# Transposes for nobody in TensorE's waits, in a macaron transformer block

### What is the reference?

```python
x = x + 0.5 * _L0_ffn_ref(_layernorm(x), ...)
x = x + _L0_attn_ref(_layernorm(x), ...)
x = x + 0.5 * _L0_ffn_ref(_layernorm(x), ...)

def _L0_attn_ref(...):       # 8 heads of 32
    q, k, v = (hidden_states @ W + b, each reshaped to (b, n, g, h))
    scores = jnp.einsum('bngh,bmgh->bnmg', q, k) / scale
    ctx = jnp.einsum('bnmg,bmgh->bngh', softmax(scores), v)

def _L0_ffn_ref(...):        # 16 heads of 16, 8 experts, latent of 64
    h = _rmsnorm(x, gamma1)
    q = (h @ Wq + bq).reshape(b, t, H, HD)
    kv = ((h @ Wdown + bdown) @ Wup + bup).reshape(b, t, H, 2 * HD)
    k, v = jnp.split(kv, 2, axis=-1)
    att = softmax(jnp.einsum('bthd,btgd->bthg', q, k) / sqrt(HD))   # heads of one token
    out = jnp.einsum('bthg,btgd->bthd', att, v).reshape(b, t, D)
    x = x + (out @ Wo + bo)
    h2 = _rmsnorm(x, gamma2)
    gate = softmax(h2 @ Wg + bg)
    return x + jnp.einsum('btd,edf,bte->btf', h2, We, gate)
```

### What does the change do?

Before it starts its order, TensorE now waits for the identity and transposes it 16 times into bank 0. Four pieces of the order get such transposes ahead of their own waits: 16, 10, 12 and 8 of them; the 12 come behind a wait for the last exponentials of attention, which read bank 0. Nothing reads what the transposes write.

```diff
+        def turn_nothing(e, times):
+
+            for n in range(times):
+                e.transpose(psum[:, 0, n % 4 * P:(n % 4 + 1) * P], ident[:, :], ident[:, :])
+
         def pe_program(e):
+            e.wait_ge(s_const, 1)
+            turn_nothing(e, 16)
             for piece in orders["PE"]:
                 name, k = piece[0], piece[1]
                 s = k % B
+                if piece == ("scores", 0):
+
+                    turn_nothing(e, 16)
+                elif piece == ("kv", 0, 1):
+                    turn_nothing(e, 10)
+                elif piece == ("q", B, 1):
+
+                    e.wait_ge(a_exp, halves - 1)
+                    turn_nothing(e, 12)
+                elif piece == ("values", units - 1):
+                    turn_nothing(e, 8)
                 for count in before.get(piece, ()):
                     e.wait_ge(*count)
```

### What did one profiled run look like?

One profiled execution on the slowest core, in us unless ns is written; L12 is line 12 of the kernel. 1 busy time (PEld: TensorE's weight loads), 2 busy tenths in 40 slices (PEclk: granted clock), 3 DMA queues, 4 the chain that ended last, 5 costly groups with the idle time before them and its releaser, 6 DMA issues.

```text
span 1038.6 us, 28227 instructions
## 1 busy us (share of the span) xinstructions
PE 985.5 (95%) x11232; PEld 774.3 (75%) x11232; DVE 814.7 (78%) x1236; ACT 675.4 (65%) x1411; POOL 767.3 (74%) x789
## 2 busy tenths in 40 slices
PE   6789999999999989999999999878999999999998
PEld 5678888888888766666667667556888788888886
DVE  6767887787776469999999999997877776776754
ACT  5766575575775457778778777676775665755742
POOL 7867796686784549899899898997676775866734
PEclk9899999999999999999999999999999999999999
DMA  6210000000000000000000000000000000000001
GB/s 206 72 43 1 2 2 1 3 2 1 2 2 2 1 1 2 2 2 2 2 2 2 2 2 2 2 1 3 2 22 1 22 2 22 22 2 22 22 2 41
DMA packets 7854, 14.20 MB, mean 14 GB/s; under 512 B 1833, under 2 KB 5548, under 8 KB 7726
## 3 DMA queue, kind: packets, MB, share of 16 engines
q1 hardware_dynamic: 7726, 12.41, 3.5%
HBM read 8.21 MB, written 4.19 MB: 12 GB/s over the span
## 4 chain that ended last, share of the span: by engine, by line
PE 83%; DVE 8%; issue 4%; POOL 3%; ACT 1%; DMA 0%; SPq 0%; DVEq 0%; POOLq 0%; ACTq 0%
PE psum L492 55%; PE psum L875 5%; PE psum L885 4%; PE psum L901 4%; PE psum L665 3%; PE psum L676 3%; DVE late L1178 3%; DVE oT L1172 3%; PE psum L786 2%; PE psum L777 1%; PE psum L767 1%; PE psum L801 1%; PE psum L727 1%; POOL kvx L1566 1%; DVE hT L1164 1%
## 5 line engine op out<-in xcount | busy, mean ns | idle before, releaser
L492 PE MATMUL psum<-we,h 128*128 128x512 f32 x1536 | 394.9, 402 | 0.0
L492 PEld LDWEIGHTS psum<-we,h 128*128 128x128 f32 x1536 | 278.5, 189 | 59.2
L1146 DVE SCALAR_TENSOR_TENSOR X<-psum,gate,X 128x256 f32<-128x256 f32 x260 | 125.2, 481 | 60.2 <-PE psum L492 50.3
L1524 POOL TENSOR_TENSOR late<-late 128x512 f32<-128x512 f32 x63 | 81.3, 1290 | 121.0 <-ACT late L1320 121.0
L1382 ACT ACTIVATE kvx<-psum 128x1024 f32<-128x1024 f32 x126 | 129.0, 1025 | 62.3 <-PE psum L885 60.7
L1172 DVE TENSOR_REDUCE oT<-psum 128x128 fp32r<-128x1024 f32 x128 | 154.6, 1219 | 14.8 <-PE psum L875 14.5
L1320 ACT ACTIVATE late<-psum,gate 128x256 f32<-128x256 f32 x252 | 104.5, 465 | 89.3 <-PE psum L492 54.4
L1178 DVE TENSOR_REDUCE late<-kvx 128x256 f32<-128x2048 f32 x63 | 143.4, 2276 | 0.2 <-POOL late L1566 0.2
L1566 POOL TENSOR_TENSOR kvx<-kvx,late 128x2048 f32<-128x2048 f32 x32 | 125.1, 3908 | 16.5 <-ACT late L1389 16.4
L1566 POOL TENSOR_TENSOR late<-kvx,late 128x2048 f32<-128x2048 f32 x31 | 121.7, 3927 | 19.8 <-ACT late L1389 19.8
L1241 ACT ACTIVATE kvx<-kvcs,mask 128x512 f32<-128x512 f32 x132 | 86.2, 728 | 26.7 <-DVE kvcs L1046 25.4
(11 more groups left out here) (169 smaller groups left out, 1957.0 us busy)
## 6 DMA issues: line engine op xcount, KB each, us to landing
X<-in_L_attn_hidden_states SPq DMA_DIRECT2D x8, 512.0 KB, 5.5
out<-X SPq DMA_DIRECT2D x7, 512.0 KB, 2.6
X<-in_L_ffn_We SPq DMA_DIRECT2D x2, 1024.0 KB, 10.8
out<-X SPq DMA_DIRECT2D x1, 384.0 KB, 2.3
kvx<-in_L_ffn_Wq SPq DMA_DIRECT2D x1, 256.0 KB, 3.3
kvx<-in_L_ffn_Wup SPq DMA_DIRECT2D x2, 128.0 KB, 3.3
kvx<-in_L_ffn_Wo SPq DMA_DIRECT2D x1, 256.0 KB, 4.3
X<-in_L_attn_Wk SPq DMA_DIRECT2D x1, 256.0 KB, 2.8
```

The source lines that it names most:

```text
L492: ins = e.matmul(out_ap, l, r, start=(n == 0), stop=(n == len(terms) - 1))
L1146: e.scalar_tensor_tensor(out=xi, in0=psum[:, u % 3, w * D:(w + 1) * D], scalar=gate[k % 2][:, i, 2 * n + w:2 * n + w + 1], in1=xi, op0=ALU ...
L1524: own.step(e.tensor_tensor(y[:, 0:2, :], y[:, 0:2, :], y[:, 2:4, :], ALU.add))
```

### How long did it take before?

| what | value |
|---|---|
| median of 3 runs | 1037.88 us (1037.39 to 1037.90) |
| the profiled execution | 1040.44 us, span 1038.6 us, granted clock 0.993 |
| TensorE busy | 985.5 us (95%) |
| VectorE busy | 814.7 us (78%) |
| ScalarE busy | 675.4 us (65%) |
| GpSimd busy | 767.3 us (74%) |
| chain that ended last, by engine | PE 83%, DVE 8%, issue 4%, POOL 3%, ACT 1% |

### What did the forecast say?

TensorE was taken to bound most of the kernel, with the change acting in its waits. The terms summed as 1037.9 - 2.0 - 0.3 - 0.9 + 0.1 = 1034.8 us, range 1031.9 to 1037.6.

### Did it help?

The edit hardly moved the run time (-0.2%).

| | before | after |
|---|---|---|
| median of 20 runs each | 1038.26 us (1037.27 to 1041.08) | 1036.53 us (1034.49 to 1038.77) |
| ratio, 95% interval | | 0.998 [0.9973, 0.9987] |
| profiled execution | 1040.44 us, span 1038.6 us, clock 0.993 | 1037.63 us, span 1035.2 us, clock 0.992 |

What follows compares the result with a forecast made beforehand.

Steps and rivals of the forecast that it cites:

- The opening: Kernel start: sixteen early transposes leave TensorE fast for gamma rows, first tokens' transposes and products behind; 2.0 us net gained.
- The first scores: Second and third filler, around the scores at 24.28 us: half clock costs TensorE some 2 us, GpSimd is busy; 0.3 us gained.
- The seam: Attention's handover to the second FFN: queries of 2.90 us halve at full speed, other engines are full; 0.9 us gained.
- The last filler: Eight transposes ahead of the last values need about 0.9 us where TensorE waits 0.46 us; 0.1 us lost.

Runs made afterwards that it cites:

- The control: 16 matmuls of one row and one column in place of the 16 opening transposes, nothing else of the change, against before: 1042.24 us, ratio 1.0049.

### Why was the prediction right in direction and too large in size?

The forecast was 1034.8 us, 3.1 us below before; measured were 1.7 us (20 runs, ratio 0.998 [0.9973, 0.9987]) and 1.5 us again on another occasion (0.9985 [0.9977, 0.9994]). The time lies in the forecast range.

**Main cause.** The gain comes from the 26 transposes around the first scores, which keep TensorE's clock at its upper level (2.4 GHz) in the work behind them. With the sixteen opening transposes alone the kernel took 1039.94 us against 1038.61 of before; with these 26 added it took 1036.46 us against 1037.94, as much as the whole change (1036.45). Before, the clock was at half (1.2 GHz) in 25 to 30 us. In the five traces with the 26 transposes it was full there or nearly (0.96 or more), and the queries of the second job came 1.03 to 2.59 us sooner. The clock over all runs says the same: on average 0.9943 to 0.9984 of full speed in the kernels with the 26, 0.9915 and 0.9917 before, 0.9886 with the opening alone. Without the opening the 26 measured 0.5 us alone and 0.9 us with the seam's fillers, neither clear of the noise; that they are the main part then rests on the traces and the clock. How 1.0 us and more of lead becomes 1.5 us at the end in one of these kernels and 0.5 us in another is not reconstructed.

**The opening, forecast 2.0 us: mis-sized, and not the source of the gain.** That early transposes can take the slow phase on themselves was right: in one trace the gamma rows fell from 4.18 to 2.23 us. The step that failed was to count this, and fast transposes behind it, as gain on the path. First, it does not happen every time: in three of five traces with these sixteen the gamma rows took 4.18 us all the same. Two of the three are of fast kernels, the whole change (that execution took 1036.52 us) and the opening with the first scores (1036.54 us), and each lies at its kernel's median. So the gain was there without the fast gamma rows. Second, where it does happen, the first tokens' transposes wait for an input that GpSimd normalises from 8.38 us on, whatever the gamma rows do. TensorE stood still for 1.91 us in front of them, the granted clock fell to half (0.55 in 10 to 15 us), and they took 2.22 us for eight, as slow as before (1.97). With the opening alone the first scores stood 0.89 us sooner, not 2.0. Third, the lead did not last: the execution of the changed kernel with fast gamma rows was 1.34 us ahead of the one without at the first scores and 0.73 us behind it at 51 us, since the half clock came back in it at 45 us.

With the opening alone the kernel even lost 1.3 us, so the forecast owes its right direction in the main to a term of 0.3 us and not to the one of 2.0 us: that part is luck. What the opening adds to the rest is open: by the medians 0.6 us (1036.45 against 1037.01 us without it), with intervals that overlap and no step in the traces that shows how. That the opening is on the path to the end is shown from the other side: when tiny matmuls pushed it back by 3.3 us, the kernel took 4.3 us more.

**The first scores, forecast 0.3 us: too small.** The failed step was to take GpSimd's full engine as the reason that the half clock there cost little. With these fillers alone the queries of the second job came 1.52 us sooner in the trace, so GpSimd did not absorb it. The kernel measured only 0.5 us (ratio 0.9994 [0.9982, 1.0006]), near the forecast for another reason: the half clock came back at 29.6 and at 46.6 us, and at 50.5 us the lead was gone.

**The seam, forecast 0.9 us: nothing that shows in the time.** With the seam's fillers alone the kernel took 1038.59 us against 1038.61. The clock did what was forecast, queries in 1.66 us instead of 2.90. The failed step was to count most of it: GpSimd had no idle time between two normalisations, 7.07 us apart before and 7.14 us after. In the traces of the whole change and of the seam alone 0.33 and 0.36 us were left behind the seam, somewhat over a third of the forecast and too little for the medians. The prediction even named this engine as full, and should have read its timeline there.

**The last filler, forecast 0.1 us lost: nothing lost.** By the forecast's own figures, 0.9 us of transposes in a wait of 0.46 us, it should have been 0.4 us. But behind the filler TensorE still waited 0.70 us for GpSimd.

**What the terms did not contain.** The fillers do not always remove the half clock; in some executions they move it. In the first trace of the changed kernel it comes back at 45 us, where four transposes take 1.11 us instead of 0.66, and a batch of scores 1.93 us instead of 1.09. The lead over before fell there from 2.27 us (at 46.44 us of before) to 1.03 us (at 50.48 us). In the second trace of the same kernel it does not come back there, and 5 of the first 20 runs have a mean clock of 1.000. With the opening alone the mean clock over the runs was lower than before (0.9886 against 0.9915), and the kernel 1.3 us slower. That this lower clock is all of the loss is not shown. A second suspect are TensorE's standstills inside batches, which lie elsewhere in every kernel: four of them, 2.6 us in all, in the one trace of the opening alone, and one of 0.7 us in the one trace of the opening with the first scores. The control meant to part the two had a cost of its own. So the terms could not be added, which the sum did: alone they measure 1.3 slower, 0.5 faster and nothing.

The Trainium skill, TensorE: Matmul & The Clock Gate, section What's actually happening, says that the throttled state is the default and that activity releases it, and that the point where this happens differs from run to run. The runs agree: two kernels with the same TensorE program up to the gamma rows took 2.21 us for them in one traced execution and 4.18 us in the other. The skill's advice in the section HAM oscillation, to leave TensorE no long idle gaps, is borne out at the first scores, where a wait of 3.34 us was partly filled and the clock behind it stayed full; at the seam the clock obeyed it as well, but there the others waited for GpSimd and the time did not change.

### What carries over to other kernels?

Fill a wait of TensorE only where its next work releases the engine that sets the pace; read that engine's own timeline across the gap first, since a full GpSimd swallowed 0.9 of 1.2 us of faster queries. Test such fillers together as well as one by one: the sixteen at the opening made the kernel 1.3 us slower alone and were part of a gain of 1.5 us in company. Effects of this size need many runs of each kernel, and more than one trace: two traces differed by 3.4 us where the medians differed by 1.7, and the first trace of the changed kernel showed fast gamma rows that a second one, just as fast in the end, did not have.

### What was not expected of the hardware?

- TensorE stands still inside a batch without any wait in the program. One place gave 3.06 us in one execution and 0.73 us in another of the same instructions; other places gave 0.17 to 1.30 us. A 16 KB instruction load lay in or shortly before the three that were looked at (3.06, 0.73 and 0.96 us), but other such loads passed without a standstill.
- Sixteen transposes at TensorE's start left it fast for the gamma rows in two traces (2.23 and 2.21 us) and not in three (4.18 us each).
- The granted clock is shown as 1.00 at the start, yet work is slow: gamma rows 4.18 us, eight transposes 1.97 us against 1.09 us later. The durations, not the clock column, tell it there.
- Matmuls of one row and one column are not free: 32 records took 6.98 us, 218 ns each, while the transposes of the identity took 3.68 us for sixteen at their slowest.
